# In the second way left, GpSimd takes every fourth copy of the repacking of the residual patches

## The chip, the cores and the metric

The kernel runs on one core of one Trainium2 chip. The metric is the device time of one execution in microseconds (us); lower is better. The engines are TensorE (PE for its matrix products, PEld for its weight loads), VectorE (DVE), ScalarE (ACT), GpSimd (POOL) and the queue that issues the transfers (SyncE, SP). An engine works through its instructions in order and waits for others on semaphores.

## The reference

The input `x` is [4, 48, 256, 256] in f32. Four layers each add a block of the group-normalised image to the image. Layer 0 is a channel attention, layers 1 and 2 sweep the image with a small convolution, and layer 3 is a gated convolution with a filter over 8x8 patches. The change lies in layer 2, in its last sweep. Cut to that:

```
def step(w, b):
    def f(carry, inp):
        nxt = inp + _conv1d(carry, w, b)     # 48 x 48 channels, 5 taps
        return (nxt, nxt)
    return f
...
r0 = ws[0]                                   # to the right, over the 256 columns
_, r_rest = jax.lax.scan(step(right_w, right_b), r0, ws[1:])
R = jnp.concatenate([r0[None], r_rest], 0)
l0 = R[Ww - 1]                               # and back to the left
_, l_rest = jax.lax.scan(step(left_w, left_b), l0, R[Ww - 2::-1])
L = jnp.concatenate([l0[None], l_rest], 0)[::-1]
...
x = x + _L1_conv_ref(_gn(x), ...)
x = x + _L2_conv_ref(_gn(x), ...)
x = x + _L3_conv_ref(_gn(x), ...)            # ends with the filter over 8x8 patches
```

Each column needs the one before it, so that a way is a chain of 256 steps.

## The kernel before

The image is held as 96 partitions (48 channels by two parities) and is worked through in 16 blocks (NB) of 16 columns (BLK). A block of the image in SBUF is one tile of 96 x 8192 f32, 3 MB. `right_left_phase` does the way right and the way left of one layer. It is called for layer 1 with `patches=None` and for layer 2 with `patches` set; only the second call repacks.

The way left ("the way back"), in steps t = H .. STEPS-1, 16 of them to a block m:

- PE makes the convolution of a step in 18 products (`filled_back`, L273), nine for each of two chains of two images, and adds to what was put into PSUM before.
- ACT does three things in each step. `fill(t + 2)` (L637) copies the column of the way right, two steps ahead, into PSUM. `keep_state(t)` (L644) copies the finished step from PSUM to `state`, a ring of four. `repack(m, n)` (L655) copies one sixteenth of the finished block m out of the result tile into a tile `px`, in the order in which the patches are wanted.
- DVE rounds the step for PE (L338, L340) and takes statistics of the finished block (L136).
- POOL adds the state to the residual, which lies in the result tile (`place`, L730), and counts `placed`. Three result tiles take turns.
- SP issues all transfers, in one order written out by hand, given below.

The repacking of block m is in 16 copies, n = 0 .. 15, one a step, and starts 20 steps after the block's own first step. Four copies make a quarter q; a quarter fills one of the two `px` tiles. After the fourth copy of a quarter ACT counts `px_made`, SP then stores the tile to `patches` in two transfers (L578), and their landing counts `px_stored`. ACT waits for `px_stored` before the first copy of a quarter, until the store of the quarter two before has landed:

```
if n % 4 == 0 and PX_PARTS * m + q >= 2:
    act.wait_ge(px_stored[q % 2], 32 * ((PX_PARTS * m + q) // 2))
```

SP's order for a block is this; each wait holds up all that stands behind it:

```
store_back(m - 1)       # L569, waits for placed; 3 MB to x3
store_patches(m - 2, 3) # L578, waits for px_made
load_residual(m + 1)    # L555, 3 MB
store_patches(m - 1, 0)
store_patches(m - 1, 1)
load_back(m)            # L564, waits for filled == 16 m + 15; 3 MB of the way right
store_patches(m - 1, 2)
```

The fill that `load_back(m)` waits for is the one that ACT does just behind the copy n = 8, the first of quarter 2 of block m - 1. The copy n = 11 stands in the step that finishes block m, whose `place` lets `store_back(m)` go.

POOL's `place` calls run in a loop of the machine (`pool.Fori`) over five times three blocks. After the last step ACT has 20 copies left, with nothing else to do between them.

Of the kernel before, what the change touches and what calls it, by code (L numbers as in the profile page):

```python
# [24 lines left out]
B, C, H, W = 4, 48, 256, 256  # L25
C2 = 2 * C
BLK = 16
NB = H // BLK
# [492 lines left out]
def right_left_phase(nc, names, src, taps_right, taps_left, right, dst, residual, stats, patches=None):  # L521
# [5 lines left out]
    with Phase(nc, "rl") as ph:  # L527
# [10 lines left out]
        back_out = [ph.sem(f"back_out{k}") for k in range(3)]  # L538
        placed, measured = ph.sem("placed"), ph.sem("measured")
        px_made = ph.sem("px_made")  # L540
        px_stored = [ph.sem(f"px_stored{k}") for k in range(2)]
        block = ph.block()

        @block.sync
        def _(sp):
            def load(n, k):
                for d, s in col_parts("up", src, n, wide[k][:, :]):
                    sp.dma_start(s, d).then_inc(loaded[k], 16)

            def store(n, k):  # L550
                sp.dma_start(right[:, bass.ds(BLK * n, BLK)], lines[k][:, :, :, :]).then_inc(stored[k], 16)

            def load_residual(m):
                for d, s in col_parts(names[0], residual, NB - 1 - m, results[m % 3][:, :]):
                    sp.dma_start(s, d).then_inc(whole[m % 3], 16)  # L555

            def load_back(m):

                k = 1 - m % 2
                sp.wait_ge(ch.filled, BLK * m + BLK - 1)  # L560
                if m == 0:
                    sp.wait_ge(placed, 1)
                for part in (UPPER, LOWER):
                    sp.dma_start(lines[k][part], right[part, BLK * (LAST - 1 - m):BLK * (LAST - m)]).then_inc(back_in[k], 16)  # L564

            def store_back(m):
                sp.wait_ge(placed, BLK * m + BLK)
                for d, s in col_parts(names[1], dst, NB - 1 - m, results[m % 3][:, :]):
                    sp.dma_start(d, s).then_inc(back_out[m % 3], 16)  # L569

            def store_patches(m, q):
                if patches is None:
                    return
                sp.wait_ge(px_made, PX_PARTS * m + q + 1)
                n = NB - 1 - m
                for hp in range(2):
                    rows = patches[:, n % 2, hp, 8 * q:8 * q + 8, n // 2].rearrange("c x q n -> c x (q n)")
                    sp.dma_start(rows, px[q % 2][hp * C:(hp + 1) * C, :, :].rearrange("p (j q) n -> p j (q n)", q=2)).then_inc(px_stored[q % 2], 16)  # L578

            load(0, 0)  # L580
            load(1, 1)
            load_residual(0)
            with sp.Fori(0, LAST // 2) as i:
                for k in range(2):
                    ch.hold_stepped(sp, BLK * (2 * i + k) + BLK)
                    load(2 * i + k + 2, k)
                    store(2 * i + k, k)
            for c in range(CHAINS):
                sp.wait_ge(ch.stepped[c], BLK * (NB - 1))
            load_residual(1)  # L590
            for k in range(2):
                sp.wait_ge(stored[k], 16 * (LAST // 2))
            for c in range(CHAINS):
                sp.wait_ge(ch.stepped[c], BLK * NB)
            load_residual(2)
            for m in range(NB):
                if m >= 1:
                    store_back(m - 1)
                if m >= 2:
                    store_patches(m - 2, 3)  # L600
                    if m + 1 < NB:
                        sp.wait_ge(measured, m - 1)
                        sp.wait_ge(back_out[(m - 2) % 3], BACK_OUT * ((m - 2) // 3 + 1))
                        load_residual(m + 1)
                if m >= 1:
                    store_patches(m - 1, 0)
                    store_patches(m - 1, 1)
                if m < LAST:
                    load_back(m)
                if m >= 1:  # L610
                    store_patches(m - 1, 2)
            store_back(NB - 1)
            store_patches(NB - 2, 3)
            for q in range(PX_PARTS):
                store_patches(NB - 1, q)
            for k in range(3):
                sp.wait_ge(back_out[k], BACK_OUT * len(range(k, NB, 3)))
            if patches is not None:
                for k in range(2):
                    sp.wait_ge(px_stored[k], 16 * 2 * 2 * NB)  # L620

        @block.scalar
        def _(act):
            def fill(t):

                n, at = (STEPS - 1 - t) // BLK, (STEPS - 1 - t) % BLK
                if t - DEPTH < H:
                    for c in range(CHAINS):
                        act.wait_ge(ch.stepped[c], t - DEPTH + 1)
                else:  # L630
                    act.wait_ge(ch.copied, t - DEPTH - TURN)
                if n >= LAST:
                    for c in range(CHAINS):
                        act.wait_ge(ch.stepped[c], STEPS - t)
                elif at == BLK - 1:
                    act.wait_ge(back_in[n % 2], 32 * ((LAST - 1 - n) // 2 + 1))
                nc.scalar.copy(ch.line(t), lines[n % 2][:, at].rearrange("p b n -> p (b n)")).then_inc(ch.filled, 1)  # L637

            def keep_state(t):
                for c in range(CHAINS):  # L640
                    act.wait_ge(ch.rest[c], t + 1)
                if t - TURN > DEPTH:
                    act.wait_ge(placed, t - TURN - DEPTH + 1)
                nc.scalar.copy(state[:, t % DEPTH].rearrange("p b n -> p (b n)"), ch.line(t)).then_inc(ch.copied, 1)  # L644

            def repack(m, n):

                q, w, e = n // 4, n // 2 % 2, n % 2
                if n == 0:
                    act.wait_ge(placed, BLK * m + BLK)  # L650
                if n % 4 == 0 and PX_PARTS * m + q >= 2:
                    act.wait_ge(px_stored[q % 2], 32 * ((PX_PARTS * m + q) // 2))
                v = results[m % 3][:, :].rearrange("p (k q b e i j) -> p k q b e i j", k=NB, q=2, b=B, e=2, i=HALF // 2)
                o = px[q % 2][:, :, :].rearrange("p (j q) (b k e) -> p q b e k j", q=2, b=B, e=2)
                ins_ = nc.scalar.copy(o[:, w, :, e], v[:, :, w, :, e, q].rearrange("p k b j -> p b k j"))  # L655
                if n % 4 == 3:
                    ins_.then_inc(px_made, 1)

            fill(H)
            fill(H + 1)  # L660
            for t in range(H, STEPS):
                if t + 2 < STEPS:
                    fill(t + 2)
                keep_state(t)
                n = t - TURN - BLK - REPACK_FROM
                if patches is not None and n >= 0:
                    repack(n // BLK, n % BLK)
            if patches is not None:
                for n in range(BLK * NB - BLK - REPACK_FROM, BLK * NB):
                    repack(n // BLK, n % BLK)  # L670
# [46 lines left out]
        @block.gpsimd  # L717
        def _(pool):
            def place(m, tile, count, first=False):
                pool.wait_ge(whole[tile], WHOLE_IN * count + WHOLE_IN)  # L720
                for r in range(BLK):
                    if first and r == 0:
                        for c in range(CHAINS):
                            pool.wait_ge(ch.stepped[c], H)
                        row = lines[1][:, BLK - 1]
                    else:
                        pool.wait_ge(ch.copied, BLK * m + r)
                        row = state[:, (TURN + r) % DEPTH]
                    at = step_view(results[tile][:, :], False, BLK - 1 - r, 0, B)
                    nc.gpsimd.tensor_tensor(at, at, by_sub_block(row), ALU.add).then_inc(placed, 1)  # L730

            ch.clear(pool)
            with pool.Fori(0, NB // 2) as i:
                for k in range(2):
                    for r in range(BLK):
                        for c in range(CHAINS):
                            ch.take_rest(pool, BLK * (2 * i + k) + r, r, c, lines[k][:, r, 2 * c:2 * c + 2, :])
            place(0, 0, 0, first=True)
            with pool.Fori(0, 5) as i:
                for j in range(3):  # L740
                    place(3 * i + 1 + j, (1 + j) % 3, i + (1 + j) // 3)

# [1474 lines left out]
```

## Time and profile before

| | |
|---|---|
| device time, median of 3 runs | 9964.6 us (9959.47 to 9966.01) |
| the profiled execution's own time | 9973.78 us |
| its span | 9972.0 us |
| instructions | 200872 |
| PE busy over the span | 93% |
| DVE, ACT, POOL busy over the span | 76%, 33%, 48% |
| granted TensorE clock, mean | 0.962 |

The profile is of one execution. Its times are counted from the start of the span. It is read by stretches, as the stages have different limits: the way back of layer 1 lies at 4033 to 4593 us, that of layer 2 at 6391 to 7071 us, and the copies that ACT has left reach to 7103 us. A view of waits says who waited for whom; a timeline lists instructions in order of time, with the idle time before each in brackets and what ended it. "DMA share" is the mean busy share of the core's 16 DMA engines; values a little above 1 come from packets being counted whole in the stretch in which they start.

### The profile page before, as it was taken

How to read it: one execution, taken by the hardware profiler on the slowest of the kernel's cores; microseconds unless marked ns; L12 is line 12 of the kernel's file. 1: busy time of each engine (PE TensorE's matmuls, PEld its weight loads, DVE VectorE, ACT ScalarE, POOL GpSimd, SP SyncE). 2: the span in 40 equal slices, each digit the busy share in tenths (PEclk: the TensorE clock that was granted, in tenths of full speed). 3: DMA queues.
4: the chain of work that ended last, by engine and by line, in shares of the span. 5: the costliest groups of instructions: out<-in, count | busy, mean ns of one | idle time of the engine just before them, and what ended most of it. 6: DMA issues, size and time to landing. Idle time of an engine off the chain costs nothing. (4 is left out here: it accounts for less than half of the span.)

```text
span 9972.0 us, 200872 instructions
## 1 busy us (share of the span) xinstructions
PE 9323.6 (93%) x67960; PEld 8668.0 (87%) x67960; DVE 7562.5 (76%) x17507; ACT 3296.0 (33%) x3571; POOL 4806.1 (48%) x4443
## 2 busy tenths in 40 slices
PE   6999789998999899997999989988599999999989
PEld 5999756668999899997999989988599999999954
DVE  7778256556888688997888868877688888889844
ACT  2233155541235400442225510277433333333300
POOL 3555134434555455775555545656355455545500
PEclk9999699998999999998999999999799999999999
DMA  6553068787855555686865555499688888878889
GB/s 202 167 170 122 9 171 204 191 188 140 179 137 177 164 177 177 205 273 149 177 146 170 178 168 178 163 284 287 154 129 132 131 132 131 134 125 135 130 272 361
DMA packets 1187610, 1725.21 MB, mean 173 GB/s; under 512 B 833082, under 2 KB 1080192, under 8 KB 1109632
## 3 DMA queue, kind: packets, MB, share of 16 engines
q1 hardware_dynamic: 1187040, 1718.09, 68.2%
q8 instruction: 299, 4.90, 0.2%
q14 instruction: 271, 2.22, 0.1%
HBM read 845.92 MB, written 578.81 MB: 143 GB/s over the span
## 5 line engine op out<-in xcount | busy, mean ns | idle before, releaser
L273 PE MATMUL du_sum<-du_high,sw_down_high 96*96 96x256 f32 x6132 | 1082.4, 285 | 70.4 <-DVE du_high L320 43.2
L273 PE MATMUL du_sum<-du_low,sw_down_high 96*96 96x256 f32 x6132 | 1116.8, 291 | 0.2
L273 PE MATMUL du_sum<-du_high,sw_down_low 96*96 96x256 f32 x6132 | 1075.0, 284 | 1.8 <-issue 1.8
L730 POOL TENSOR_TENSOR rl_wide<-rl_wide,rl_state 96x512 f32<-96x512 f32 x510 | 843.1, 1653 | 391.7 <-ACT rl_state L644 391.7
L1813 PE MATMUL gf_four<-gf_full_high,l_w_hid_full_high 128*128 128x256 f32 x3072 | 884.4, 288 | 52.0 <-DMA gf_left<-gf_full_high 45.8
L273 PEld LDWEIGHTS du_sum<-du_high,sw_down_high 96*96 96x96 f32 x6132 | 828.8, 164 | 79.1 <-DVE du_high L320 45.0
L968 POOL TENSOR_TENSOR gf_full_low<-gf_sums,gf_full_high 96x2080 fp32r<-96x2080 f32 x128 | 595.9, 4656 | 614.0 <-DVE gf_hid_a L1897 609.0
L331 POOL TENSOR_TENSOR du_low<-du_lines,du_high 96x128 fp32r<-96x128 f32 (+1 forms) x1024 | 614.7, 600 | 570.1 <-DVE du_lines L321 570.1
L1813 PE MATMUL gf_four<-gf_full_low,l_w_hid_full_high 128*128 128x256 f32 x3072 | 869.7, 283 | 4.7 <-DMA gf_left<-gf_full_low 4.7
L1813 PE MATMUL gf_four<-gf_full_high,l_w_hid_full_low 128*128 128x256 f32 x3072 | 873.3, 284 | 0.0
L331 POOL TENSOR_TENSOR rl_low<-rl_lines,rl_high 96x128 fp32r<-96x128 f32 (+1 forms) x1024 | 614.1, 600 | 535.4 <-DVE rl_lines L321 535.4
L1813 PE MATMUL gf_four<-gf_left,l_w_hid_left_twice 128*128 128x256 f32 x3072 | 871.0, 284 | 0.0
L1813 PE MATMUL gf_four<-gf_left,l_w_hid_left_low 128*128 128x256 f32 x3072 | 869.6, 283 | 0.0
L331 POOL TENSOR_TENSOR du_low<-du_state,du_high 96x128 fp32r<-96x128 f32 x1020 | 613.2, 601 | 521.9 <-DVE du_state L321 521.9
L962 POOL TENSOR_TENSOR gf_sums<-gf_block 96x520 f32<-96x520 f32 x512 | 602.0, 1205 | 524.9 <-DVE gf_hid_a L1897 517.3
L273 PEld LDWEIGHTS du_sum<-du_high,sw_down_low 96*96 96x96 f32 x6132 | 829.1, 164 | 2.0 <-issue 2.0
L273 PEld LDWEIGHTS du_sum<-du_low,sw_down_high 96*96 96x96 f32 x6132 | 793.5, 163 | 32.3 <-issue 1.1
L436 ACT COPY du_wide<-du_state 96x512 f32<-96x512 f32 x510 | 626.5, 1228 | 507.3 <-DVE du_state L321 507.3
L1279 POOL TENSOR_TENSOR co_low<-co_raw,co_high 128x2880 fp32r<-128x2880 f32 x64 | 508.4, 7943 | 523.5 <-ACT co_high L1271 523.5
L637 ACT COPY rl_sum<-rl_lines 96x512 f32<-96x512 f32 x510 | 325.7, 639 | 1195.9 <-DVE rl_lines L321 1195.9
L1297 PE MATMUL co_x_rest<-co_high,co_pair 128*96 128x432 f32 x2048 | 709.8, 360 | 0.0
L968 POOL TENSOR_TENSOR va_full_low<-va_block,va_full_high 96x1300 fp32r<-96x1300 f32 x128 | 383.7, 3013 | 561.1 <-ACT va_full_high L918 561.1
(230 smaller groups left out, 25463.5 us busy)
## 6 DMA issues: line engine op xcount, KB each, us to landing
co_raw<-in_x_chunks SPq DMA_DIRECT2D x64, 1728.0 KB, 7.0
du_wide<-x SPq DMA_DIRECT2D x64, 1536.0 KB, 20.7
up<-du_wide SPq DMA_DIRECT2D x128, 768.0 KB, 12.4
down<-du_lines SPq DMA_DIRECT2D x28, 3072.0 KB, 27.5
right<-rl_lines SPq DMA_DIRECT2D x28, 3072.0 KB, 19.5
rl_wide<-up SPq DMA_DIRECT2D x32, 2048.0 KB, 8.5
rl_wide<-x SPq DMA_DIRECT2D x32, 2048.0 KB, 16.2
x<-rl_wide SPq DMA_DIRECT2D x32, 2048.0 KB, 10.9
```

The lines of the kernel that those rows point to most:

```text
L273: mm = self.nc.tensor.matmul(self.half_line(r, c), w[0:kk, k, :], x[0:kk, (r - 1) % RING, 2 * c:2 * c + 2, k:k + PAIRS], start=(n == 0 and ...
L331: self.nc.gpsimd.tensor_tensor(self.low_of(r, 2 * c, nb), state[:, 0:nb], self.high_of(r, 2 * c, nb), ALU.subtract)\
L436: nc.scalar.copy(result(k, r), by_sub_block(state[:, (TURN + r) % DEPTH])).then_inc(placed, 1)
L637: nc.scalar.copy(ch.line(t), lines[n % 2][:, at].rearrange("p b n -> p (b n)")).then_inc(ch.filled, 1)
L730: nc.gpsimd.tensor_tensor(at, at, by_sub_block(row), ALU.add).then_inc(placed, 1)
L962: last = g.tensor_tensor(self.sums4[:, 4 * t:4 * t + 4, :], d[x], d[y], op)
L968: g.tensor_tensor(self.full["low"][u % self.slots][0:C2, :, :], rows, self.full["high"][u % self.slots][0:C2, :, :], ALU.subtract).then_in ...
L1279: nc.gpsimd.tensor_tensor(low[n % SPLITS][:, :, :], raw[n % RAW_TILES][:, 1:NR, :], high[n % SPLITS][:, 1:NR, :], ALU.subtract)\
L1297: nc.tensor.matmul(s[0:C2, 0:REACH * (hi - lo)], w, high[:, y:y + REACH, lo:hi], start=begin and at == a, stop=end and at == a + 1)
L1813: mm = nc.tensor.matmul(four[tile][t // 2][:, (t % 2) * HN:(t % 2 + 1) * HN], w[0:k, t, 128 * tile:128 * tile + 128], px[0:k, 4 * t + 2 * ...
```

## The change

In layer 2 the copies with n % 4 == 3, the last of each quarter, are made by GpSimd in place of ScalarE: 64 of 256. GpSimd makes its copy behind the `place` of the same step and counts a new semaphore `px_ended`; ScalarE now counts `px_made` behind the third copy of a quarter; SP waits for both before it stores a quarter. GpSimd waits for `px_stored` like ScalarE. The loop around `place` is kept for layer 1 and written out for layer 2, since the index of a copy is a number of the program. The access patterns of a copy, which are the same on both engines, move to a helper.

```diff
+        px_ended = ph.sem("px_ended")
...
+        def repacked(m, n):
+
+            q, w, e = n // 4, n // 2 % 2, n % 2
+            v = results[m % 3][:, :].rearrange("p (k q b e i j) -> p k q b e i j", k=NB, q=2, b=B, e=2, i=HALF // 2)
+            o = px[q % 2][:, :, :].rearrange("p (j q) (b k e) -> p q b e k j", q=2, b=B, e=2)
+            return o[:, w, :, e], v[:, :, w, :, e, q].rearrange("p k b j -> p b k j")
...
                 sp.wait_ge(px_made, PX_PARTS * m + q + 1)
+                sp.wait_ge(px_ended, PX_PARTS * m + q + 1)
...
             def repack(m, n):
 
-                q, w, e = n // 4, n // 2 % 2, n % 2
+                if n % 4 == 3:
+                    return
                 if n == 0:
                     act.wait_ge(placed, BLK * m + BLK)
...
-                ins_ = nc.scalar.copy(o[:, w, :, e], v[:, :, w, :, e, q].rearrange("p k b j -> p b k j"))
-                if n % 4 == 3:
+                ins_ = nc.scalar.copy(*repacked(m, n))
+                if n % 4 == 2:
                     ins_.then_inc(px_made, 1)
...
                     nc.gpsimd.tensor_tensor(at, at, by_sub_block(row), ALU.add).then_inc(placed, 1)
+                    n = BLK * (m - 1) + r - REPACK_FROM if patches is not None else -1
+                    if n >= 0:
+                        repack(n // BLK, n % BLK)
+
+            def repack(m, n):
+
+                if n % 4 != 3:
+                    return
+                if n == 3:
+                    pool.wait_ge(placed, BLK * m + BLK)
+                if PX_PARTS * m + n // 4 >= 2:
+                    pool.wait_ge(px_stored[n // 4 % 2], 32 * ((PX_PARTS * m + n // 4) // 2))
+                nc.gpsimd.tensor_copy(*repacked(m, n)).then_inc(px_ended, 1)
...
-            with pool.Fori(0, 5) as i:
-                for j in range(3):
-                    place(3 * i + 1 + j, (1 + j) % 3, i + (1 + j) // 3)
-
+            if patches is None:
+                with pool.Fori(0, 5) as i:
+                    for j in range(3):
+                        place(3 * i + 1 + j, (1 + j) % 3, i + (1 + j) // 3)
+            else:
+                for m in range(1, NB):
+                    place(m, m % 3, m // 3)
+                for n in range(BLK * NB - BLK - REPACK_FROM, BLK * NB):
+                    repack(n // BLK, n % BLK)
```

## Rows read from the trace of the kernel before

**Rows 1.** Busy time per engine in two ways back, layer 1's, then layer 2's

```profile
core 0: us, PE busy (x) PEld busy (x) DVE busy (x) ACT busy (x) POOL busy (x), PEclk, DMA share, GB/s
4033.00:4593.00 560.00, 556.18 (x4582) 555.78 (x4580) 534.52 (x1262) 271.90 (x507) 423.50 (x257) 1.00 0.72 242
6391.00:7071.00 680.00, 600.65 (x4580) 594.31 (x4578) 540.22 (x1261) 516.60 (x745) 423.49 (x257) 0.92 0.86 267
```

**Rows 2.** Who waited for whom in 6391:7110, us in total, times, longest

```profile
POOL rl_wide L730 <- ACT rl_state L644: 255.9, 255, 7.6
...
ACT rl_px L655 <- DMA patches<-rl_px: 116.1, 30, 11.2
...
PE rl_sum L273 <- ACT rl_sum L637: 75.5, 25, 6.1
```

**Rows 3.** Timeline of ACT in one block: start, us, and in brackets the idle before

```profile
6708.29 1.09 ACT L655 COPY rl_px<-rl_wide 96x512 f32<-96x512 f32 x1 [2.48 <-DMA patches<-rl_px]
...
6714.37 1.15 ACT L655 COPY rl_px<-rl_wide 96x512 f32<-96x512 f32 x1
6715.31 0.69 ACT L637 COPY rl_sum<-rl_lines 96x512 f32<-96x512 f32 x1
...
6720.29 1.06 ACT L655 COPY rl_px<-rl_wide 96x512 f32<-96x512 f32 x1 [3.77 <-DMA patches<-rl_px]
6721.16 0.67 ACT L637 COPY rl_sum<-rl_lines 96x512 f32<-96x512 f32 x1
```

**Rows 4.** Timeline of SP's queue in the same block

```profile
6697.33 4.68 SPq L555 DMA_DIRECT2D rl_wide<-x  x2
6704.71 11.69 SPq L578 DMA_DIRECT2D patches<-rl_px  x4
6721.86 1.14 SPq L564 DMA_DIRECT2D rl_lines<-right  x2
6728.41 0.85 SPq L578 DMA_DIRECT2D patches<-rl_px  x2
6729.30 1.90 SPq L569 DMA_DIRECT2D x<-rl_wide  x1
```

**Rows 5.** Issues of load_back, the first and the last of twelve in 6500:7000

```profile
6506.14 1.25 SPq L564 DMA_DIRECT2D rl_lines<-right  x2
...
6985.08 1.14 SPq L564 DMA_DIRECT2D rl_lines<-right  x2
```

**Rows 6.** Two stretches of that block, columns as in rows 1

```profile
6722.00:6723.00 1.00, 1.00 (x7) 1.00 (x8) 0.00 (x0) 1.00 (x2) 0.57 (x1) 0.73 0.00 0
...
6724.00:6733.00 9.00, 9.00 (x70) 9.00 (x69) 7.66 (x19) 7.95 (x12) 6.08 (x4) 0.90 0.97 302
```

**Rows 7.** DMA packets by size, in 6724:6733 and in 6733:6737

```profile
DMA packets 99, 2.72 MB, mean 302 GB/s; under 512 B 16, under 2 KB 16, under 8 KB 16
...
DMA packets 838, 1.51 MB, mean 377 GB/s; under 512 B 48, under 2 KB 816, under 8 KB 816
```

**Rows 8.** Timeline of POOL, the end of block 7 and the last step

```profile
6727.40 1.69 POOL L730 TENSOR_TENSOR rl_wide<-rl_wide,rl_state 96x512 f32<-96x512 f32 x1 [1.40 <-ACT rl_state L644]
...
7068.86 1.52 POOL L730 TENSOR_TENSOR rl_wide<-rl_wide,rl_state 96x512 f32<-96x512 f32 x1 [0.62 <-ACT rl_state L644]
```

**Rows 9.** Groups by form, whole span: busy us, mean ns, idle before

```profile
L730 POOL TENSOR_TENSOR rl_wide<-rl_wide,rl_state 96x512 f32<-96x512 f32 x510 | 843.1, 1653 | 391.7 <-ACT rl_state L644 391.7
...
L249 POOL MEMSET rl_low<- 97x1040 f32 x2 | 1.9, 969 | 36.3 <-POOLq L56 36.3
...
L655 ACT COPY rl_px<-rl_wide 96x512 f32<-96x512 f32 x256 | 289.1, 1142 | 116.1 <-DMA patches<-rl_px 116.1
...
L340 DVE TENSOR_TENSOR rl_low<-rl_sum,rl_high 96x256 fp32r<-96x256 f32 x510 | 214.7, 421 | 17.5
```

**Rows 10.** Timeline of ACT behind the last step

```profile
7090.08 7.19 ACT L655 COPY rl_px<-rl_wide 96x512 f32<-96x512 f32 x8 [11.21 <-DMA patches<-rl_px]
7099.01 3.69 ACT L655 COPY rl_px<-rl_wide 96x512 f32<-96x512 f32 x4 [1.74 <-DMA patches<-rl_px]
```

More of the change, by code:

```diff
@@ L646, in repack @@
             def repack(m, n):
-                q, w, e = n // 4, n // 2 % 2, n % 2
+                if n % 4 == 3:
+                    return
                 if n == 0:
                     act.wait_ge(placed, BLK * m + BLK)
[L651 to L654, printed above, removed]
-                ins_ = nc.scalar.copy(o[:, w, :, e], v[:, :, w, :, e, q].rearrange("p k b j -> p b k j"))
-                if n % 4 == 3:
+                if n % 4 == 0 and PX_PARTS * m + n // 4 >= 2:
+                    act.wait_ge(px_stored[n // 4 % 2], 32 * ((PX_PARTS * m + n // 4) // 2))
+                ins_ = nc.scalar.copy(*repacked(m, n))
+                if n % 4 == 2:
                     ins_.then_inc(px_made, 1)
```

## The prediction

> **What bounds the kernel now.** The change touches one stage, so I compare it first with a stage that is its double but for the repacking. The way back of layer 1 and that of layer 2 run the same 255 steps with the same 4580 products and almost the same DVE work. Layer 1 takes 560 us with PE busy throughout, 2.18 us a step; layer 2 takes 680 us, with the clock granted at 0.92 and ACT busy for 516.60 us in place of 271.90 [rows 1]. So the repacking costs this stage 120 us. That is what a change to it could win at the very most, and the question is whether those 120 us are ACT's work or something else.
>
> The view of waits says something else. ACT stood idle before a copy into px for 116.1 us, in 30 waits, until a store of patches had landed; PE waited 75.5 us for ACT's fills, and POOL for ACT [rows 2]. An engine that waits 116 us has no want of time; what is late is the store.
>
> Why does it land late? I follow one block. In ACT's timeline there are two waits: 2.48 us before n = 4, and 3.77 us before n = 8 [rows 3]. The store that the second waits for, quarter 0, was issued at 6704.71 [rows 4] and released ACT at 6720.29, after 15.6 us. A store with an empty queue before it takes far less. Behind the last step quarter 1 is copied from 7090.08 for 3.7 us (half of the row's 7.19 and a little) and releases ACT at 7099.01, which is some 5.2 us for the store [rows 10]. So 10 us of the 15.6 are other transfers, the residual above all (issued at 6697.33, right before it) [rows 4].
>
> Then I look at the transfers themselves. From 6722 to 6723 not a byte moved; from 6724 to 6733 the DMA engines were at 0.97 [rows 6]. The stretch without traffic ends with load_back, issued at 6721.86 [rows 4]. Its issue waits for the fill that ACT makes right behind copy n = 8 (6721.16) [rows 3], which waits for the landing of quarter 0. This is a closed ring: landing of quarter 0, copy n = 8, fill, load_back, and behind load_back in the queue quarter 2, store_back, quarter 3, residual, quarter 0 of the next block. The ring is walked once a block: twelve issues of load_back from 6506.14 to 6985.08 are 43.5 us apart [rows 5], where 16 steps of 2.18 us would be 34.9. Only two terms of the ring are ACT's, the copy n = 8 and the fill, 1.6 us from 6720.29 to 6721.86. The other 42 are transfers.
>
> **The change part by part.** *The copies taken from ACT.* One copy costs ACT 0.94 us (6714.37 to the next start at 6715.31) [rows 3], and 64 of them go: 60 us of ACT's time. They are n = 3, 7, 11 and 15. n = 8, the copy on the ring, stays. The time freed at n = 3 and n = 7 stands right before the waits at n = 4 and n = 8 and makes these waits longer by the same amount. The time freed at n = 11 and n = 15 stands where no store is waited for and PE sets the step. I count zero while the queue is full, that is for the 13 blocks with a load_back behind the first repacking.
>
> *The copy on GpSimd.* The trace has no copy on this engine. Its add on a tile of the same 512 elements, with two inputs and a strided output, takes 1653 ns; its memset of 1040 elements takes 969 ns, so 512 would be 0.48 us [rows 9]. A copy has one input more than the one and one fewer than the other: I take the middle, 1.1 us, and keep 0.48 and 1.65 as ends. ACT needs 1.14 us for the very copy [rows 9]. Four steps hold 4 x 1.65 + 1.1 = 7.7 us of POOL's work in 8.7 us, so POOL keeps up, even at 1.65; and `keep_state` looks back to a `place` of three steps before.
>
> The Trainium skill, in its GPSIMD Engine Reference (3.1 Elementwise, and 4.1 Engine selection), holds that the engine is about two times slower than VectorE at work with two inputs and about at line rate with one; its best loop of 1.8 cycles an element gives an estimate of 0.77 us for 512. By that figure the delay below would be 1.5 us in place of 1.84, and the sum would be the same.
>
> *The delay of each store.* The copy that ends a quarter comes no longer at once behind `keep_state`, but behind `place`. At the end of the block `place` ends at 6729.09 [rows 8]; with 0.06 us to start and 1.1 for the copy, quarter 2 is ready at 6730.25 and not at 6728.41 [rows 4]: 1.84 us late (1.2 to 2.4 with the ends). SP issues store_back behind it, 0.89 us later as before, so this is 1.84 us late too (6731.14 for 6729.30). Residual, quarter 3 and quarters 0 and 1 follow in the same order.
>
> What hides this is the queue. In 6724:6733 there are 99 packets and only the 16 smallest are under 2 KB; in 6733:6737 there are 816 [rows 7]. Patches go in packets of 1 KB, the others in larger ones. So quarter 2, issued at 6728.41, did not move before 6733: it stood behind load_back for 4.6 us. From an issue to the first byte it takes about 1.3 us with an empty queue (load_back: 6721.86, nothing before 6723) [rows 4, 6]. The new issue at 6730.25 can move at 6731.6 and still stands behind load_back, with 1.4 us to spare; the cover is gone once the copy takes over 2.5 us. Quarter 0 has 10 us of cover. Cost while the queue is full: zero. If that cover were gone, 13 x 1.84 = 24 us.
>
> *The end of the stage.* In the last two blocks there is no load_back and the cover is gone. There the last store_back leaves 1.84 us late, behind the last `place` at 7068.86 [rows 8], and with it the chain of landings that ACT's last copies wait for. Against this, behind the last step ACT makes three copies a quarter in place of four, with POOL's beside them, and two quarters of this chain (those that start at 7090.08 and 7099.01) get shorter by 0.93 us each [rows 10]: -1.86. One store that lands just in time in block 13 may now cost a wait of up to 1 us. Together -0.6 to +1.5 us; I take +0.5.
>
> *The rest.* SP's second wait and POOL's unrolled loop issue nothing new on the queue; zero.
>
> Sum: 9973.78 for the profiled execution + 0 + 0.5 = 9974.3. That execution was 9.2 us above the median of the runs; on the median's footing, 9965.
>
> **The rivals.** *It is ACT's time after all* (0.08). For it: ACT is busy for 516.60 of 680 us [rows 1], so nearly all of a step that doesn't wait, and the fills have little lead. Then up to 64 x 0.94 = 60 us go: 9905. Against it: the waits of 116 us [rows 2].
>
> *Quarter 0 lands sooner* (0.07). Quarter 1 comes into the queue 1.84 us later and competes less with quarter 0 for the memory. A us a block would be 13 us: 9952. Nothing in the rows shows that one slows the other.
>
> *The store is on the ring* (0.14), which ends on the slower side. If the copy takes over 2.5 us, or the queue drains sooner than in this block, the delay of quarter 2 and of store_back moves all transfers behind them, once a block: up to 24 us with a copy of 1.1 us, 9989, and 13 us more for each further us of the copy. Against it: the 4.6 us of cover.
>
> *GpSimd's copy holds up VectorE* (0.03). DVE's rounding stands between two products. If each copy stopped DVE for its whole length, that is up to 64 x 1.1 = 70 us: 10035. Against it: `place` runs under nearly every DVE instruction of this stage, and L340 still takes 421 ns [rows 9]. The Trainium skill (SBUF — State Buffer, two separate sides) describes such a lock, for DVE instructions with two inputs in SBUF or in a mode with two ports; here DVE's instructions read PSUM and at most one tile of SBUF, so by that rule too nothing is held.
>
> **How the numbers follow.** The forecast has 0.68 and its own range is 9955 to 9975 (the spread of the runs, and the ends of the last stage). About 0.2%, 20 us, is what a measurement of this kernel tells from no change. The faster case is the first rival and a larger second: 0.10. Slower is the third beyond 20 us, the fourth, and part of a mis-sized cover: 0.15. The rest is the same: 0.75. For 8 in 10 the range takes in the second rival and most of the third: 9945 to 9989.
>
> **What the profile after would show.** If I am right: ACT's waits for patches grow from 116 us by some 20 to 40 us, while its busy time falls by about 70; load_back stays 43.5 us apart; POOL has 64 copies of about 1.1 us; store_back is issued 1.8 us later behind copy n = 8 than before; the granted clock stays at 0.92. The prediction is wrong if load_back comes closer together (first or second rival) or further apart with a longer stretch without traffic before store_back (third), or if L340 is longer than 421 ns (fourth).

## The result, and the profile after

The changed kernel takes 9976.06 us (median of 20 executions, 9960.44 to 9998.21), the kernel before 9963.61 (20 executions, 9951.74 to 9976.65). The ratio is 1.0014, with a 95% interval of 1.0008 to 1.0021: 12 us slower in the medians, within the 0.2% that I called no change. Forecast were 9965 us and a range of 9945 to 9989. The range holds the time; the forecast's own narrower range of 9955 to 9975 ends 1 us below it, and the interval leaves out 1, so a small cost that I had put at zero is to be explained. The profiled execution of after took 9981.9 us, its span is 9980.1.

The two ways back of after, columns as in [rows 1]:

```profile
4033.00:4593.00 560.00, 560.00 (x4612) 559.78 (x4611) 533.67 (x1263) 272.87 (x509) 423.61 (x259) 1.00 0.72 242
6391.00:7071.00 680.00, 594.63 (x4527) 587.97 (x4526) 531.05 (x1239) 446.69 (x676) 468.19 (x310) 0.92 0.87 265
```

ACT has lost 70 us of work against [rows 1] and POOL has gained 45. The granted clock is the same 0.92, the DMA share and the rate nearly so. The freed time went into waiting. Who waited for whom in 6391:7130, as in [rows 2]:

```profile
ACT rl_px L663 <- DMA patches<-rl_px: 136.1, 31, 11.9
...
PE rl_sum L273 <- ACT rl_sum L646: 85.2, 27, 7.2
...
POOL rl_px L751 <- DMA patches<-rl_px: 24.3, 4, 13.7
```

ACT now waits 20 us more before a copy into px, and POOL 24 us, all of it behind the last step, where it waits beside ACT. The groups of the two copies and of DVE's rounding, as in [rows 9]:

```profile
L751 POOL COPY rl_px<-rl_wide 96x512 f32<-96x512 f32 x64 | 73.6, 1152 | 24.3 <-DMA patches<-rl_px 24.3
...
L663 ACT COPY rl_px<-rl_wide 96x512 f32<-96x512 f32 x192 | 217.8, 1146 | 136.1 <-DMA patches<-rl_px 136.1
...
L340 DVE TENSOR_TENSOR rl_low<-rl_sum,rl_high 96x256 fp32r<-96x256 f32 x510 | 214.6, 421 | 17.5
```

POOL's copy takes 1152 ns, as long as ACT's 1146. The rounding keeps its 421 ns. One block of SP's queue, as in [rows 4], and the first and last of twelve issues of load_back, as in [rows 5]:

```profile
6705.70 2.97 SPq L587 DMA_DIRECT2D patches<-rl_px  x2
6708.77 4.44 SPq L563 DMA_DIRECT2D rl_wide<-x  x2
6714.35 11.82 SPq L587 DMA_DIRECT2D patches<-rl_px  x4
6731.70 1.14 SPq L572 DMA_DIRECT2D rl_lines<-right  x2
6740.40 0.83 SPq L587 DMA_DIRECT2D patches<-rl_px  x2
6741.27 3.37 SPq L577 DMA_DIRECT2D x<-rl_wide  x2
```

```profile
6508.71 1.16 SPq L572 DMA_DIRECT2D rl_lines<-right  x2
...
6993.40 1.14 SPq L572 DMA_DIRECT2D rl_lines<-right  x2
```

The issue of quarter 2 comes 8.70 us behind that of load_back, where it was 6.55 in [rows 4]. In front of this issue POOL's copy stands behind `place`, in the timeline of POOL; the last row is the last `place` of the way:

```profile
6737.60 1.67 POOL L738 TENSOR_TENSOR rl_wide<-rl_wide,rl_state 96x512 f32<-96x512 f32 x1 [1.75 <-ACT rl_state L653]
6739.19 1.13 POOL L751 COPY rl_px<-rl_wide 96x512 f32<-96x512 f32 x1
...
7081.36 1.52 POOL L738 TENSOR_TENSOR rl_wide<-rl_wide,rl_state 96x512 f32<-96x512 f32 x1 [0.64 <-ACT rl_state L653]
```

The twelve issues of load_back are (6993.40 - 6508.71) / 11 = 44.06 us apart, where they were 43.54. From the first `place` of the way back (6393.32 in the trace of after, 6391.21 before) to the last it is 688.0 us, and was 677.6 [rows 8]: 10.4 us more, where the two spans, 9972.0 and 9980.1, are 8.1 apart. So the loss lies here. From the last `place` to the last landing of patches it is 39.2 us, and was 39.0.

So the ring that the prediction found is still what sets the pace, and it is a little longer. The experiments ask which of the four moved copies makes it so, and by what.

### The profile page after: what moved, and what is told of

It is laid out like the page before. It is cut to its first block and busy times, and to the rows that moved or that the text cites. A ratio compares the mean times of both kernels' runs of the same rounds, so it can differ in the third digit from the quotient of the medians.

```text
span 9980.1 us, 200700 instructions
## 1 busy us (share of the span) xinstructions
PE 9319.0 (93%) x67960; PEld 8651.6 (87%) x67960; DVE 7560.0 (76%) x17507; ACT 3226.7 (32%) x3507; POOL 4875.8 (49%) x4507
```

## The experiments

Each was timed in five rounds beside the kernel before on the same chip. The diffs of e3 to e7 and of e11 are against the changed kernel, the others against the kernel before. The cost is not of one size in every comparison: the changed kernel lost 12 us in the medians of the first and 20 in e8. The table gathers what the text below needs. "Way back" is from the first to the last `place` of layer 2. "q2" and "store_back" are when those stores are issued (of store_back, the first of its two transfers), counted from the landing of quarter 0, mean of eleven blocks. "GB/s" is what the DMA engines moved in the stretch from 20 to 24 us behind the issue of load_back, mean of eleven blocks: it is the stretch in which the end of store_back moves. All but the ratio is of one profiled execution each, worked out from the issues, landings and packets of its trace. The way back of a single execution says little alone: among the seven kernels without a late quarter 2 it lies between 667 and 678, and the four others are above, at 681 to 691.

| kernel | q2 | store_back | GB/s | way back | ratio to before, 95% |
|---|---|---|---|---|---|
| before | 8.46 | 9.35 | 187 | 677.6 | |
| after | 10.14 | 11.01 | 173 | 688.0 | 1.0014 [1.0008, 1.0021] |
| e8, after once more | 10.22 | 11.10 | 177 | 688.1 | 1.0024 [1.0013, 1.0035] |
| e3, both engines copy | 10.27 | 11.15 | 177 | 691.3 | 1.0020 [1.0011, 1.0029] |
| e6, only n = 11 moved | 10.02 | 10.90 | 178 | 680.9 | 1.0023 [1.0014, 1.0032] |
| e1, loop written out | 8.23 | 9.11 | 189 | 670.8 | 1.0005 [0.9996, 1.0014] |
| e2, copies left out | 5.16 | 8.84 | 195 | 666.9 | 0.9991 [0.9982, 1.0000] |
| e4, second copies moved | 8.28 | 9.16 | 190 | 673.8 | 1.0001 [0.9992, 1.0010] |
| e5, all but n = 11 moved | 8.50 | 9.38 | 205 | 674.4 | 1.0003 [0.9994, 1.0012] |
| e9, store_back alone late | 8.16 | 10.09 | 185 | 677.6 | 1.0000 [0.9991, 1.0009] |
| e12, store_back later still | 8.50 | 11.79 | 197 | 667.5 | 0.9994 [0.9985, 1.0003] |

### The loop of `place` written out, and nothing else (e1_unroll_only)

```diff
-            with pool.Fori(0, 5) as i:
...
+            else:
+                for m in range(1, NB):
+                    place(m, m % 3, m // 3)
```

> Only the loop around GpSimd's adds is written out; all copies stay on ScalarE. Late stores theory (the changed kernel is 12 us slower because each store and what stands behind it in SP's order is issued about 2 us later): the same as before, 0 us within 5. Unrolled code theory (fetching the straight code costs): all of it here, +12 us. Contention theory (GpSimd's copy disturbs): 0.

Measured: 9969.87 us beside 9967.63. The ratio is 1.0005, but its interval reaches to 1.0014 and so does not exclude the cost alone; the ring is not longer (load_back every 43.25 us). e4, e5, e9 and e12 have the loop written out too, and lie at 0.9994 to 1.0003. So the cost is not the loop's but the copies'.

### The fourth copies left out altogether (e2_left_out)

```diff
             def repack(m, n):
+                if n % 4 == 3:
+                    return
...
-                if n % 4 == 3:
+                if n % 4 == 2:
                     ins_.then_inc(px_made, 1)
```

> The fourth copy of each quarter is left out altogether (that part of the patches stays zero, the amount stored is the same), ScalarE makes 192 copies, and a quarter is ready one step, about 2.2 us, sooner. If ScalarE's time is worth anything while the queue is full, up to -60 us. Late stores theory: a store that leaves sooner than in the kernel before gains little where it stands behind others, 0 to -10 us, of which 2 to 4 us come from the end of the stage.

Measured: 9956.48 us beside 9967.63; by the ratio 9 us are won, and between 0 and 18 by its interval. This is what taking 60 us of work from ACT can win when the work goes nowhere, with each quarter ready a step sooner besides. It shows that ACT's time did not bound the stage: the first rival's 9905 us is ruled out.

### ACT makes all 256 copies, GpSimd repeats the fourth ones behind it (e3_both_copy)

```diff
-                if n % 4 == 3:
-                    return
...
+                pool.wait_ge(px_made, PX_PARTS * m + n // 4 + 1)
```

> ScalarE makes all 256 copies as before, and GpSimd makes the last of each quarter once more behind it, to the same place, and the store waits for it. So the stores are as late as in the changed kernel and ScalarE has no relief. Late stores theory: +12 us like the changed kernel, up to +16 with the longer end of the stage. If ScalarE's relief was worth something in the changed kernel, clearly more than +16. Unrolled code and contention theories: +12 too.

Measured: 9983.74 us beside 9967.63. The cost is there in full (and the way back is the longest, 691.3 us) though ACT has its old work. So it is not what ACT has to do that costs; the stores wait for GpSimd's copies here too.

### GpSimd makes the second copy of each quarter (e4_second_copy)

```diff
-                if n % 4 == 3:
+                if n % 4 == 1:
                     return
```

> GpSimd makes the second copy of each quarter, not the last, so that ScalarE has the same relief and GpSimd the same work, but no store waits for GpSimd. Late stores theory: the same as before, -2 us within 5. Contention theory and unrolled code theory: +12 us, like the changed kernel.

Measured: 9964.17 us beside 9967.63. ACT is rid of as many copies and POOL makes as many, two steps before the store needs them. Nothing is lost, and nothing won. So neither a copy on POOL as such nor its reading and writing of SBUF beside the other engines costs anything; the fourth rival is ruled out by this too.

### All but n = 11, and only n = 11 (e5_not_eleven, e6_only_eleven)

```diff
+ON_POOL = (3, 7, 15)        # e6_only_eleven: (11,)
...
-                if n % 4 == 3:
+                if n in ON_POOL:
                     return
```

> GpSimd makes the copies n = 3, 7 and 15, ScalarE keeps n = 11. So quarter 2 and store_back leave as early as before, and quarters 3, 0 and 1 (and the residual behind quarter 3) about 2 us late. If the cost hangs on store_back's delay: the same as before, 0 us within 5. If it hangs on the residual's and quarter 3's: +8 to +12 us.

> GpSimd makes n = 11 alone, the copy behind the last add of a block. Quarter 2 and store_back leave about 1.8 us late, quarter 3 and the residual wait for nothing of GpSimd's. If the cost hangs on store_back's delay: +8 to +12 us, with the big packets' time per block up by over 1 us. If on the residual's and quarter 3's own: 0.

Measured: 9966.15 and 9984.35 us beside 9963.51. Three of the four copies moved cost nothing clear of noise (1.0003, at most 12 us by the interval); the one of quarter 2 moved alone costs all. (The way back of e6's one profiled execution is only 3.3 us longer than that of before; its time of 9970.7 us lies 14 below the median of its runs, so that this one figure of the table says little.) In e5_not_eleven quarter 3 and the residual go out 1.9 and 3.1 us later than before, and this costs nothing.

### The whole change once more (e8_after_again)

> The changed kernel once more, on the chip of these runs, as the measure for the three others: +12 us, 8 to 17.

Measured: 9983.59 us beside 9963.51, so the cost seen at first is seen again on the chip on which e5, e6 and e7 ran.

### store_back late, quarter 2 on time (e9_store_late, e12_store_later)

When copy n = 11 is late, two things are: quarter 2, and store_back, which SP issues behind it. Here GpSimd, its loop written out, makes two (four) plain copies of 0.62 us into a spare tile behind the last `place` of a block, and store_back alone waits for them.

```diff
                 sp.wait_ge(placed, BLK * m + BLK)
+                if patches is not None and m >= 1:
+                    sp.wait_ge(px_ended, 2 * m)     # e12_store_later: 4 * m
...
+                        for k in range(2):          # e12_store_later: range(4)
...
+                            nc.gpsimd.tensor_copy(spare[:, :], results[(m - 1) % 3][:, 0:512]).then_inc(px_ended, 1)
```

> ScalarE makes all copies and quarter 2 leaves as early as before. Behind the last add of a block GpSimd makes two plain copies of 512 elements to a spare tile, and store_back alone waits for them, so that it leaves some 1.7 us late. If the cost of the changed kernel hangs on the time at which store_back is issued: +8 to +12 us, with store_back's packets slower by about a tenth though its first one moves no later. If it hangs on quarter 2's lateness: +2 us, from the end of the stage.

> GpSimd's place loop is written out and, behind the last place of each block, GpSimd makes four plain copies of 96 x 512 elements into a spare tile, for which store_back alone waits; ScalarE makes all 256 repacking copies, so quarter 2 of the patches is issued as before. In e9_store_late two such copies made store_back 0.74 us late and cost nothing; four should make it about 2 us late, a little more than the 1.66 us of the changed kernel. If the cost of the changed kernel comes from store_back's own issue, this kernel is 10 to 20 us slower than before and store_back's 32 KB packets take about 1.43 us in place of 1.31. If it comes from quarter 2 of the patches being late (and starting to land among other packets), this kernel is within 4 us of before and the packets stay at 1.31 us. If any delay of either counts by its length alone, it is at 13 x 0.5 to 13 x 1 us, between the two.

Measured: 9969.40 us beside 9966.34 with two copies, 9955.42 beside 9961.83 with four. In the first, store_back was only 0.74 us later than before, less than expected and too little to decide. The second tells more. Its queue, in one block:

```profile
6663.23 1.14 SPq L566 DMA_DIRECT2D rl_lines<-right  x2
6670.13 0.83 SPq L582 DMA_DIRECT2D patches<-rl_px  x2
6673.41 1.14 SPq L573 DMA_DIRECT2D x<-rl_wide  x2
```

Quarter 2 is issued 6.90 us behind load_back (6.55 in [rows 4]), and store_back 10.18 us behind it, more than the 9.57 us of the changed kernel (6731.70 to 6741.27). Yet nothing is lost. So a late start of store_back's issue is harmless when quarter 2 is on time.

This does not clear store_back altogether. It is issued in two transfers, partitions 32 to 95 and then 0 to 31. In e12_store_later SP has issued both 11.32 us behind load_back (6674.55), in after only 12.94 us behind it (6744.64), as its issue of the first takes 2.35 us there and 0.51 here. In the mean of eleven blocks the second transfer is issued 9.50 us behind load_back in before, 10.75 in e12_store_later (10.80 at the latest) and 11.6 to 11.9 in after, e3, e6 and e8. No run has it as late as these four with quarter 2 on time. What the cost needs is then a late quarter 2 or a late second transfer of store_back; the two are not told apart.

Not every block of the four kernels pays. In this one of after, quarter 2 was issued 7.75 us behind load_back, and the next load_back came 42.05 us after this one:

```profile
6821.44 1.14 SPq L572 DMA_DIRECT2D rl_lines<-right  x2
6829.19 0.83 SPq L587 DMA_DIRECT2D patches<-rl_px  x2
6830.06 3.26 SPq L577 DMA_DIRECT2D x<-rl_wide  x2
...
6863.49 1.14 SPq L572 DMA_DIRECT2D rl_lines<-right  x2
```

Its second transfer of store_back went out 10.82 us behind load_back. e6_only_eleven has two such blocks (quarter 2 at 7.47 and 7.59, the second transfer at 10.58 and 10.65). In these three the last 16 packets of store_back take 1.67 to 1.75 us, as in before; in the 41 other blocks of the four kernels 1.87 to 2.57.

The transfers show where the cost goes. The stretch of 20 to 24 us behind load_back, in the first and the last of eleven blocks (columns as in [rows 1]), of before, then of after, e6_only_eleven and e12_store_later:

```profile
6526.14:6530.14 4.00, 4.00 (x35) 4.00 (x34) 3.86 (x10) 3.90 (x7) 3.00 (x3) 1.00 0.81 204
6963.21:6967.21 4.00, 4.00 (x35) 4.00 (x34) 3.86 (x10) 3.88 (x7) 2.95 (x3) 1.00 0.78 182
```

```profile
6528.71:6532.71 4.00, 4.00 (x36) 4.00 (x35) 3.86 (x11) 3.88 (x7) 3.35 (x3) 1.00 0.79 176
6970.39:6974.39 4.00, 4.00 (x35) 4.00 (x34) 3.90 (x10) 3.89 (x7) 3.00 (x3) 1.00 0.78 173
```

```profile
6509.33:6513.33 4.00, 4.00 (x36) 4.00 (x35) 3.90 (x10) 3.81 (x6) 3.22 (x3) 1.00 0.76 172
6949.06:6953.06 4.00, 4.00 (x35) 4.00 (x34) 3.86 (x10) 3.88 (x6) 3.24 (x2) 1.00 0.81 169
```

```profile
6511.25:6515.25 4.00, 4.00 (x35) 4.00 (x34) 3.86 (x10) 3.89 (x7) 2.95 (x3) 1.00 0.81 195
6941.56:6945.56 4.00, 4.00 (x35) 4.00 (x34) 3.86 (x11) 3.89 (x7) 2.95 (x3) 1.00 0.79 198
```

The DMA share is nearly the same in all, 0.76 to 0.81; what differs is the bytes. In the table the four kernels with a late quarter 2 stand at 173 to 178 GB/s and the seven others at 185 to 205. Packet by packet it is this: store_back's 96 packets of 32 KB take 1.42 to 1.45 us in the mean in those four kernels and 1.30 to 1.32 in the others; the first 64, which are its first transfer, are alike, and the last 16 take 2.2 us in after and e6_only_eleven, 1.7 in before and 1.6 in e12_store_later. Its first packet starts 13.5 to 13.6 us behind load_back's issue in every kernel of the table. The residual's first packet starts 24.2 to 24.8 us behind it in the others, and 25.3 to 25.6 in the four. So the queue is not later up to the start of store_back; store_back then moves more slowly at its end.

### GpSimd makes the first copy of each quarter, and waits in ACT's place (e7_first_copy)

The prediction's ring passes through the stretch without traffic before load_back [rows 6]. If that stretch is lost time, opening the ring there wins it back. Here POOL waits for the landing and copies n = 0, 4, 8, 12, ACT's fill no longer stands behind that wait, and load_back can be issued before quarter 0 has landed.

```diff
-                if n % 4 == 3:
+                if n % 4 == 0:
                     return
...
-                if n % 4 == 0 and PX_PARTS * m + n // 4 >= 2:
+                if n % 4 == 1 and PX_PARTS * m + n // 4 >= 2:
```

> GpSimd makes the first copy of each quarter, n = 0, 4, 8 and 12, and waits for px_stored there; ScalarE waits one step later, before n = 1, 5, 9 and 13. No store waits for GpSimd, and the fill that load_back waits for now stands before ScalarE's wait and not behind it, so that the ring over the landing of quarter 0 is open at this place and the 2 us without traffic before load_back can fill. If the ring is what I take it for: faster than before by 1 to 2.5 us a block, -15 to -30 us. If it is not: the same as e4, 0 within 5; if GpSimd's wait now holds up the adds of the block's last steps and with them store_back: slower.

Measured: 9992.21 us beside 9963.51, ratio 1.0036 [1.0023, 1.0048]. The 15 to 30 us expected were not won; it is slower, for which the expectation had named GpSimd's wait. Its way back in the columns of [rows 1]:

```profile
6379.00:7059.00 680.00, 596.65 (x4579) 591.20 (x4577) 536.21 (x1255) 453.47 (x682) 472.71 (x315) 0.92 0.91 266
```

The ring was opened at this place and the DMA share went from 0.86 to 0.91. The rate did not rise with it, 266 GB/s for 267 [rows 1], and load_back still came every 44.14 us. The packets took longer (a 32 KB packet of load_back 1.88 us in place of 1.71, of store_back 1.59 in place of 1.32). But GpSimd now waits for the landing in front of its next `place`. Its waits in 6379:7130, and one of them:

```profile
POOL rl_px L751 <- DMA patches<-rl_px: 142.5, 31, 13.7
...
6678.98 1.07 POOL L751 COPY rl_px<-rl_wide 96x512 f32<-96x512 f32 x1 [7.75 <-DMA patches<-rl_px]
```

The `place` calls behind such a wait are late, and quarter 2 and store_back hang on them, so the landing of quarter 0 is still on a ring, by another way. The run therefore does not tell whether the gap was free capacity or whether this second way holds the stage. Its profiled execution took 9966.4 us, the fastest of six whose median is 9992, so that the profile doesn't show where the 29 us are either.

### The patches stored from ACT's own queue (e10_act_stores, e11_act_stores_pool)

If SP's order is in the way, a second queue would be a way out. ACT issues the stores of patches itself, each behind the last copy of its quarter; e11_act_stores_pool is e4_second_copy with this.

```diff
+            def send(m, q):
+                act.wait_ge(px_made, PX_PARTS * m + q + 1)
...
+                    act.dma_start(rows, px[q % 2][hp * C:(hp + 1) * C, :, :].rearrange("p (j q) n -> p j (q n)", q=2)).then_inc(px_stored[q % 2], 16)
...
+                if n % 4 == 0 and BLK * m + n:
+                    send((BLK * m + n - 4) // BLK, (n - 4) % BLK // 4)
```

> The kernel before, but the patches are stored from ScalarE's own queue, each quarter just before the first copy of the next; SP's order is without them. If the long landings come from standing behind 3 MB transfers in one queue, a quarter now lands in well under 10 us, the waits of 116 us nearly go, and the way back of layer 2 gets shorter by 20 to 60 us; against that ScalarE issues for about 0.9 us in every fourth step. If the stage is held by the amount of data and not by the order: within 10 us of before.

> As e10, and GpSimd makes the second copy of each quarter (n % 4 == 1). If ScalarE's 0.9 us of issuing is what limits e10, this one is up to 40 us faster than e10. If the queue is open and PE sets the step, the same as e10 within 5 us.

Measured: 10229.37 us beside 9966.34 (1.0261 [1.0247, 1.0275]) and 10216.13 (1.0254 [1.0240, 1.0268]). Both expectations failed, by 260 us. Windows of e10_act_stores (columns as in [rows 1]), then ACT's two issues and its next copy, then the landings of its stores:

```profile
6391.00:7071.00 680.00, 419.70 (x3264) 417.38 (x3264) 379.76 (x891) 358.44 (x523) 300.49 (x181) 0.79 0.68 199
6601.00:6620.00 19.00, 0.00 (x0) 0.00 (x0) 0.00 (x0) 0.00 (x0) 0.00 (x0) 0.50 0.82 239
6620.00:6632.00 12.00, 8.62 (x49) 8.63 (x50) 4.44 (x10) 8.12 (x12) 4.74 (x3) 0.60 0.02 8
```

```profile
6584.64 0.86 ACTq L653 DMA_DIRECT2D patches<-rl_px  x2
...
6593.39 0.89 ACTq L653 DMA_DIRECT2D patches<-rl_px  x2
6621.69 1.07 ACT L666 COPY rl_px<-rl_wide 96x512 f32<-96x512 f32 x1 [27.74 <-DMA patches<-rl_px]
```

```profile
DMA to landing us min/median/max: 3.9/14.3/39.0
```

Before a quarter's first copy ACT needs the store of the quarter two before. Here this is the one issued at 6584.64. It stood beside store_back and the residual on SP's queue (6584.84 and 6592.91), and its second part landed 36.6 us later, when those 6 MB were over. Meanwhile ACT stood for 27.74 us and PE for more than 19, and afterwards the DMA engines moved 8 GB/s, as all that follows hangs on ACT. What the two queues moved, in 6594:6608 and in 6614:6620 (q1 is SP's, q10 ACT's; packets, MB, share of the 16 engines):

```profile
q1 hardware_dynamic: 189, 4.75, 98.9%
q10 hardware_dynamic: 189, 0.19, 4.3%
...
q10 hardware_dynamic: 905, 0.88, 43.5%
q1 hardware_dynamic: 18, 0.16, 8.1%
```

The Trainium skill (DMA: Bandwidth & Descriptors, Queues, rings and completion order) says that a DMA engine takes turns, packet by packet, between the queues that have work for it. The trace agrees: as long as both had work, each queue moved 189 packets. But SP's are of 32 KB but for a few of 4 bytes, and ACT's of 1 KB, so that by turns ACT's queue got 0.19 MB beside 4.75 MB. Only when SP's transfers were nearly through did the 768 packets of a quarter flow. The same page (Issuing engines are not separate DMA queues) holds that issuing from several engines saves only the time to issue. With that the run agrees: the way back moved 199 GB/s, where it was 267 [rows 1].

## Why the prediction was right or wrong

**What bounds the stage** was read rightly. The ring is set by transfers: e2_left_out takes 60 us of copies away and wins 9 (0 to 18); the issue of load_back comes 1.59 us behind the landing of quarter 0 in before and after alike, which is ACT's part of the ring.

**The copies taken from ACT** bring nothing, as forecast. ACT's work fell by 70 us (about 70 forecast), and its waits for patches grew by 20 (20 to 40 forecast).

**The copy on GpSimd** was put at 1.1 us between 0.48 and 1.65, and takes 1.15; the other estimate, 0.77 us, was too low for this strided copy, and the plain copies of e9 and e12 took 0.62. POOL keeps up.

**The delay of each store** was put at 1.84 us. Measured over the blocks: quarter 2 is 1.68 us later (8.46 to 10.14 behind the landing), store_back's first transfer 1.66 and its second 2.3 (9.50 to 11.77 behind load_back), quarter 3 1.8. The residual is 3.1 us later, not 1.84 (19.51 to 22.61): SP's issue of quarter 3 ahead of it now takes 2.97 us for its two parts (at 6705.70), where it took 1.62 in the mean and 1.26 in the block of [rows 4] (at 6695.97). That I had not seen coming; e5_not_eleven has the same delay and shows that it costs nothing.

**"Cost while the queue is full: zero"** is the step that failed. Its first half held: the new issue still stood behind load_back, and quarter 2's and store_back's first packets move no later. Its second half, that a store which moves no later costs nothing, did not. The ring went from 43.54 to 44.06 us in the first profile and to 44.32 in e8_after_again, 0.5 to 0.8 us a block; the seven kernels without a late quarter 2 have 43.0 to 43.7, the four others 44.0 to 44.5. Over the way back this made 10.4 us (10.5 in e8). The cost comes with the copy n = 11 alone (e6 against e5), and not through the start of store_back's issue (e12). It stands in the rate at which the second transfer of store_back moves. I had looked at when the first byte of a delayed store moves, and never at how fast the transfer behind it moves. No row of before shows that a late issue can cost rate.

**The end of the stage** was put at +0.5 us, between -0.6 and +1.5; it is +0.2.

**The rivals.** ACT's time (9905 us): ruled out by e2. Quarter 0 lands sooner: the ring got longer, not shorter. GpSimd holds up VectorE: ruled out by the 421 ns and e4. The store is on the ring: right in that quarter 2 is the one to watch, and in the sign. But not in its mechanism, as the queue did not run dry: quarter 2's packets moved no later. The size does not tell the two apart: a lost cover would cost 24 us, and the medians differ by 12 us in the first comparison and by 16 to 21 in e3, e6 and e8. That the time fell into the range in spite of this step was luck: the cost is small, but the cover did not hide it.

**What stays open** is why the last packets of store_back are slower when quarter 2, which moves at the same time as ever, was issued 1.7 us later. Two causes are possible and no run parts them: quarter 2's own issue, or that of store_back's second transfer, which SP finished 12.6 to 12.8 us behind load_back in the four kernels (means) and 11.4 in e12. The three blocks with quarter 2 only 0.6 to 0.9 us late had both early and cost nothing, so the cost does not grow evenly with the delay. GpSimd's copy at n = 11 stands at this place in all four kernels, too; that it disturbs by itself and not by being late was not tried with the strided copy, though e12's four plain copies stand at the same place and cost nothing. The traces tell neither on which DMA engine a packet ran nor what waits between the engines. A third px tile, which would take the landing of quarter 0 off the ring, was not tried either.

No version is shown to beat the kernel before: e2_left_out does less work, and the interval of e12_store_later holds 1.

## What to carry to other kernels

A store that keeps its place in the queue is not yet free when it is issued later: here a delay of 1.7 us for quarter 2 and for the store behind it, under a full queue, cost 0.5 to 0.8 us each time round. The last copy before such a store is the wrong one to hand to an engine with other work ahead of it. Which store it is matters: three of the four last copies cost nothing (e5), and the second copy of each quarter is as much work and cost nothing (e4). Before work is moved from an engine, leave it out once: one run tells what there is to win, here about 9 us and not 60.

## What the runs showed of the hardware

*A higher DMA share need not be a higher rate.* In e7_first_copy the share rose from 0.86 to 0.91 and the rate was 266 GB/s, where it was 267; a 32 KB packet of store_back took 1.59 us in place of 1.32.

*A store in 1 KB packets on a second queue waits for one in 32 KB packets.* The queues moved as many packets, 189 each in 14 us, and so 0.19 and 4.75 MB. To the landing it took 39.0 us at the worst, in e10_act_stores, where the stores on SP's own queue need 23.7 at the most in before.

*The part of a tile in the first 32 partitions loads at about half the rate.* A 3 MB load is issued in two parts, partitions 32 to 95 and then 0 to 31. In the trace of before, load_back's first part and then its second:

```profile
6726.00:6728.00 2.00, 2.00 (x19) 2.00 (x18) 1.93 (x5) 1.26 (x2) 0.60 (x1) 1.00 1.02 442
...
6730.00:6732.00 2.00, 2.00 (x19) 2.00 (x18) 1.97 (x5) 1.96 (x4) 1.52 (x2) 1.00 1.18 246
```

It moves 442 GB/s, then 246, in these two stretches of 2 us. Over eleven blocks a packet of 32 KB takes 1.39 us in the first part and 2.37 in the second. The Trainium skill (SBUF — State Buffer, Door 1: The DMA port swizzle) puts the rate down to how many of SBUF's 16 ports the partitions of a transfer reach: all of them for 32 to 95, eight for 0 to 31. The trace agrees, with a ratio of 1.8 (1.7 by the packets).
